# A recurrence on TensorE: high and low part of the state side by side as one 64 column operand, two sums added on VectorE, biases as a product of two rows

**Profile.** The page is one execution under the profiler, slowest core; times in us unless marked ns, Lnnn a source line. Parts: engine busy times, 40 slices in busy tenths (PEclk is TensorE's granted clock), DMA queues, the critical chain, the costliest instruction groups (busy, mean ns, idle before and its releaser), DMA issues. The chain is left out here.

```text
span 2953.6 us, 152487 instructions
## 1 busy us (share of the span) xinstructions
PE 2752.6 (93%) x64289; PEld 2501.9 (85%) x64289; DVE 1758.3 (60%) x9990; ACT 2032.7 (69%) x6705; POOL 803.9 (27%) x1371
## 2 busy tenths in 40 slices
PE   1899999999999999999999999997999999898675
PEld 0799999999999999999999999995888888788332
DVE  7455555555555555555555555557777778788015
ACT  5677777777777777777777777774877888454000
POOL 3222222222222222222222222222221121232241
PEclk9999999999999999999999999998999999999677
DMA  7000000000000000000000000001100110111687
GB/s 273 4 5 5 5 5 5 5 5 5 5 5 5 5 5 5 5 5 5 5 5 4 5 5 5 5 5 47 37 30 37 37 37 16 43 40 51 226 267 307
DMA packets 63693, 115.84 MB, mean 39 GB/s; under 512 B 24768, under 2 KB 29696, under 8 KB 62880
## 3 DMA queue, kind: packets, MB, share of 16 engines
q1 hardware_dynamic: 52864, 90.18, 8.8%
q0 software_dynamic: 6624, 9.71, 0.9%
q10 hardware_dynamic: 3520, 6.20, 0.6%
HBM read 79.31 MB, written 25.30 MB: 35 GB/s over the span
## 5 line engine op out<-in xcount | busy, mean ns | idle before, releaser
L507 DVE CUSTOM_DVE_ANT_1 h_parts<-ps_ta,h_parts 128x64 f16<-128x64 f32 x1024 | 230.1, 225 | 658.7 <-ACT ps_ta L427 657.2
L425 ACT ACTIVATE h_parts<-ps_ha,z_undo 128x64 f16<-128x64 f32 x1024 | 318.5, 311 | 318.0 <-PE ps_ha L347 281.3
L347 PE MATMUL ps_ha<-h_parts,w_hi 128*128 128x32 f16 x8192 | 519.7, 177 | 0.2
L347 PE MATMUL ps_ha<-h_parts,w_lo 128*128 128x32 f16 x8192 | 514.9, 176 | 0.0
L347 PE MATMUL ps_hb<-h_parts,w_lo 128*128 128x32 f16 x8192 | 514.8, 176 | 0.0
L347 PE MATMUL ps_hb<-h_parts,w_hi 128*128 128x32 f16 x8192 | 514.6, 176 | 0.0
L347 PEld LDWEIGHTS ps_ha<-h_parts,w_hi 128*128 128x128 f16 x8192 | 395.2, 96 | 62.7 <-issue 52.3
L347 PE MATMUL ps_ha<-h_parts,w_hi_s 128*128 128x32 f16 x8192 | 368.3, 176 | 0.0
L347 PE MATMUL ps_hb<-h_parts,w_hi_s 128*128 128x32 f16 x8192 | 359.7, 176 | 0.0
L347 PEld LDWEIGHTS ps_hb<-h_parts,w_hi 128*128 128x128 f16 x8192 | 350.0, 96 | 0.0
L347 PEld LDWEIGHTS ps_ha<-h_parts,w_lo 128*128 128x128 f16 x8192 | 350.0, 96 | 0.0
(11 more groups left out here) (285 smaller groups left out, 7898.4 us busy)
## 6 DMA issues: line engine op xcount, KB each, us to landing
w<-in_w SPq DMA_DIRECT2D x32, 1024.0 KB, 8.2
r_b<-s_ln SPq DMA_DIRECT2D x32, 512.0 KB, 3.6
out_y<-x_sb SPq DMA_DIRECT2D x32, 512.0 KB, 14.5
x_sb<-in_x SPq DMA_DIRECT2D x7, 2048.0 KB, 23.6
s_wn<-wn POOLq DMA_DIRECT2D x16, 512.0 KB, 3.0
sm<-rows SPq DMA_DIRECT2D x384, 1.0 KB, 2.1
wn_c<-s_wn ACTq DMA_DIRECT2D x11, 512.0 KB, 8.9
wn_c<-s_wn SPq DMA_DIRECT2D x5, 512.0 KB, 8.4
```

What stands on the lines that cost most here:

```text
L347: ins = nc.tensor.matmul(ps_h[half][i][:, p, m % 2, s // 2, :], w[:, k, m * 128:(m + 1) * 128], hx[q][:, k, r, :], start=False, stop=last, ...
L425: nc.scalar.activation(h_hi[p][:, 2 * half:2 * half + 2, s, :], z, ACT.Tanh, scale=z_undo[:, 0:1]).then_inc(hi_ready[half], 1)
L507: nc.vector.tensor_tensor_reduce(h_lo[p][:, 2 * half:2 * half + 2, s, :], h[half][:], h_hi[p][:, 2 * half:2 * half + 2, s, :], H_SCALE, -3 ...
```

**Timings so far.**

| | before |
|---|---|
| median of 3 runs | 2966.62 us (2961.81 to 2968.17) |
| profiled execution: time, span | 2955.57 us, 2953.6 us |
| TensorE matmul busy | 2752.6 us (93%) |
| VectorE busy | 1758.3 us (60%) |
| ScalarE busy | 2032.7 us (69%) |
| GpSimd busy | 803.9 us (27%) |
| TensorE busy in 200 to 1000 us | 799.95 of 800 us, granted clock 1.00 |

**Task.**

```python
inp = tanhshrink(einsum('blc,ic->bli', seq, w_in) + b_in)     # 256 values
xgate = einsum('bli,hi->blh', inp, w_ih) + b_ih + b_hh        # 512 values
def step(h, xg):
    h_new = tanh(xg + h @ w_hh.T)
    return (h_new, h_new)
_, hs = lax.scan(step, h0, transpose(xgate))
out = einsum('blh,oh->blo', outputs, w_out) + b_out           # 128 values
...                                                           # attention and experts follow, unchanged
```

**Change tried.** The four products of `w_hi` with the high part and `w_hi_s` (that is `w_hi` divided by the low part's scale) with the low part become one product of `w_hi` with both parts side by side, 64 columns, into two PSUM regions of 32 columns; the product of `w_lo` with the high part goes into the first of the two. So a step has 32 matmuls, 16 of 32 columns and 16 of 64. VectorE adds the two regions into an SBUF tile (`z_sum`), ScalarE takes tanh of that in f32, then scales it into the f16 high part, and VectorE forms the low part with another operation than before. The PSUM tile is indexed by half and by half block (four steps), and is filled anew for each half block: the bias comes as a product of two f16 bias rows with a constant, and starts the accumulation. The copies of the biases by ScalarE are gone. Two elementwise operations per block (`xlo`, `ysq`) go from VectorE to GpSimd, and several pieces of side work move to other steps of the block.

```diff
             def pe_block(pe, g, p, ahead1=True, ahead2=True, behind=True):
...
-                    pe.wait_ge(hi_ready[0], g * T + s + 1)
-                    for half in range(2):
-                        mm(half, first_ks, w_hi, h_hi)
-                        mm(half, first_ks, w_lo, h_hi)
-                    pe.wait_ge(hi_ready[1], g * T + s + 1)
-                    mm(0, last_ks, w_hi, h_hi)
-                    mm(0, last_ks, w_lo, h_hi)
-                    pe.wait_ge(lo_ready[0], g * T + s + 1)
-                    mm(0, first_ks, w_hi_s, h_lo)
-                    pe.wait_ge(lo_ready[1], g * T + s + 1)
-                    mm(0, last_ks, w_hi_s, h_lo, last=True)
-                    mm(1, last_ks, w_hi, h_hi)
-                    mm(1, last_ks, w_lo, h_hi)
-                    mm(1, first_ks, w_hi_s, h_lo)
-                    mm(1, last_ks, w_hi_s, h_lo, last=True)
+                    def low(k, half):
+                        for m in range(2):
+                            nc.tensor.matmul(ps_h[half][s // 4][:, m, s % 4, 0, :],
+                                             w_lo[:, k, (2 * half + m) * 128:(2 * half + m + 1) * 128],
+                                             h_parts[:, q, 0, k, r, :], start=False, stop=False, skip_group_check=True)
+                    def high(k, half):
+                        for m in range(2):
+                            ins = nc.tensor.matmul(ps_h[half][s // 4][:, m, s % 4, :, :],
+                                                   w_hi[:, k, (2 * half + m) * 128:(2 * half + m + 1) * 128],
+                                                   h_parts[:, q, :, k, r, :], start=False, stop=(k == KH - 1),
+                                                   skip_group_check=True)
+                        if k == KH - 1:
+                            ins.then_inc(psum_ready[half], 1)
+                    pe.wait_ge(hi_ready[0], g * T + s + 1)
+                    for k in (0, 1):
+                        low(k, 0)
+                        low(k, 1)
+                    pe.wait_ge(lo_ready[0], g * T + s + 1)
+                    for k in (0, 1):
+                        high(k, 0)
+                        high(k, 1)
+                    pe.wait_ge(hi_ready[1], g * T + s + 1)
+                    for k in (2, 3):
+                        low(k, 0)
+                        low(k, 1)
+                    pe.wait_ge(lo_ready[1], g * T + s + 1)
+                    for half in range(2):
+                        high(2, half)
+                        high(3, half)
...
             def act_block(act, g, p, ahead1=True, ahead2=True, ahead3=True, behind=True):
                 for s in range(T):
                     for half in range(2):
-                        act.wait_ge(psum_ready[half], g * T + s + 1)
-                        z = ps_h[half][s % 2][:, p, :, s // 2, :]
-                        nc.scalar.activation(h_hi[p][:, 2 * half:2 * half + 2, s, :], z, ACT.Tanh,
-                                             scale=z_undo[:, 0:1]).then_inc(hi_ready[half], 1)
-                        nc.scalar.activation(h[half][:], z, ACT.Tanh, scale=z_undo[:, 0:1]
+                        act.wait_ge(zs_ready[half], g * T + s + 1)
+                        nc.scalar.activation(h[half][:], z_sum[half][:], ACT.Tanh, scale=z_undo[:, 0:1]
                                              ).then_inc(h_ready[half], 1)
-                    if s in (0, 1, 3, 4) and ahead1:
-                        act_seed(act, 1 - p, (0, 1, 3, 4).index(s))
+                    for half in range(2):
+                        act.wait_ge(h_ready[half], g * T + s + 1)
+                        nc.scalar.mul(h_hi[p][:, 2 * half:2 * half + 2, s, :], h[half][:], H_SCALE
+                                      ).then_inc(hi_ready[half], 1)
...
             def dve_block(dve, g, p, ahead1=True, ahead2=True, behind=True, behind2=True, behind3=True):
                 for s in range(T):
                     for half in range(2):
-                        dve.wait_ge(h_ready[half], g * T + s + 1)
-                        dve.wait_ge(hi_ready[half], g * T + s + 2)
-                        nc.vector.tensor_tensor_reduce(h_lo[p][:, 2 * half:2 * half + 2, s, :], h[half][:],
-                                                       h_hi[p][:, 2 * half:2 * half + 2, s, :], H_SCALE, -3.0e38,
-                                                       ALU.subtract, ALU.max, none[:, half:half + 1]).then_inc(lo_ready[half], 1)
+                        dve.wait_ge(psum_ready[half], g * T + s + 1)
+                        nc.vector.tensor_reduce(z_sum[half][:], ps_h[half][s // 4][:, :, s % 4, :, :]
+                                                .rearrange("q m a b -> q m b a"), AX_X, ALU.add
+                                                ).then_inc(zs_ready[half], 1)
                     if behind3:
                         dve_decay(dve, g - 3, 1 - p, s)
...
+                    for half in range(2):
+                        dve.wait_ge(hi_ready[half], g * T + s + 2)
+                        nc.vector.scalar_tensor_tensor(h_lo[p][:, 2 * half:2 * half + 2, s, :], h[half][:], H_SCALE,
+                                                       h_hi[p][:, 2 * half:2 * half + 2, s, :], ALU.mult, ALU.subtract
+                                                       ).then_inc(lo_ready[half], 1)
                     if behind3:
                         dve_reset(dve, g - 3, s)
...
             def pe_xgate(...)
+                    out = ps_h[half][part][:, m, :, 0, :]
+                    nc.tensor.matmul(out, b_parts[:, cols], b_ones[:], start=(m == 0), stop=False, skip_group_check=True)
```

More of the change, by code:

```diff
@@ L43 @@
 BN_MAX = 182.0
-H_SCALE = 2.0 ** 12
+H_SCALE = 2.0 ** 7
+B_SCALE = 2.0 ** 13
 NEG = -1.0e30
@@ L105, in rnn_layer @@
         b_g = st.sb("b_g", [128, KH])
+        b_row = st.sb("b_row", [1, 2, RH])
+        b_split = st.sb("b_split", [1, 2, RH], F16)
+        b_parts = st.sb("b_parts", [2, RH], F16)
+        b_ones = st.sb("b_ones", [2, Q], F16)
         stat_w = st.sb("stat_w", [C, 2, 32])
@@ L109, in rnn_layer @@
         mean_w = st.sb("mean_w", [C, C])
[L111 to L112 removed]
+        w_abs = st.sb("w_abs", [128, 4, 7])
+        w_scale = st.sb("w_scale", [128, 2, 7])
         s_z = st.sb("s_z", [128, 1])
@@ L122, in rnn_layer @@
         xn_lo = st.sb("xn_lo", [C, T, B], F16)
-        s_fit = st.sb("s_fit", [128, 2])
+        s_fit = st.sb("s_fit", [128, 3])
         s_all = st.sb("s_all", [128, 1])
+        s_w = st.sb("s_w", [128, 1])
+        s_b = st.sb("s_b", [128, 1])
+        y_undo = st.sb("y_undo", [128, 1])
         s_in = st.sb("s_in", [128, 1])
         z_undo = st.sb("z_undo", [128, 1])
-        b_seed = st.sb("b_seed", [128, KH])
-        b_tile = st.sb("b_tile", [128, KH, T // 2, B])
-        none = st.sb("none", [128, 2])
+        z_sum = [st.sb(f"z_sum{half}", [128, 2, B]) for half in range(2)]
+        h = [st.sb(f"h_full{half}", [128, 2, B]) for half in range(2)]
         b_out = st.sb("b_out", [C, 1])
@@ L179, in rnn_layer @@
         memp = st.sb("memp", [B, T])
-        ps_h = [[st.ps(f"ps_h{s}{i}", [128, 2, 2, T // 2, B]) for i in range(2)] for s in "ab"]
-        h = [st.ps(f"ps_t{s}", [128, 2, B]) for s in "ab"]
+        ps_h = [[st.ps(f"ps_h{s}{i}", [128, 2, T // 2, 2, B]) for i in range(2)] for s in "ab"]
+        ps_g = st.ps("ps_g", [128, 2, 2, B])
         ps_z = st.ps("ps_z", [128, KI, T * B])
         ps_y = st.ps("ps_y", [128, 512])
-        ps_w = [ps_h[0][i][:].rearrange("q g m t b -> q (g m t b)") for i in range(2)]
+        ps_w = [ps_h[0][i][:].rearrange("q m t a b -> q (m t a b)") for i in range(2)]
         loaded = st.sem("rnn_loaded")
@@ L217, in rnn_layer @@
         bits_set = st.sem("bits_set")
-        seed_ready = st.sem("seed_ready")
+        zs_ready = [st.sem(f"zs_ready_{s}") for s in "ab"]
+        row_step = st.sem("row_step")
+        bias_split = st.sem("bias_split")
+        bias_ready = st.sem("bias_ready")
         lo_ready = [st.sem(f"lo_ready_{s}") for s in "ab"]
@@ L247, in rnn_layer @@
         mem_ready = st.sem("mem_ready")
[L249 to L252, removed]
+        NLOADS = 16
+        CONSTS = 7
+        SPLITS = 4
         def tokens(g):
@@ L299, in pe_inproj, with pe_xgate @@
                 last.then_inc(z_ready, 1)
-            def pe_xgate(pe, g, p, n):
-                half, odd = GATES[n]
-                if n == 0:
+            def pe_xgate(pe, g, p, part, half):
+                if part == 0 and half == 0:
                     pe.wait_ge(ilo_ready, g + 1)
-                pe.wait_ge(seed_ready, 4 * g + n + 1)
-                for m in (2 * half, 2 * half + 1):
+                steps = slice(part * (T // 2) * B, (part + 1) * (T // 2) * B)
+                for m in range(2):
+                    cols = slice((2 * half + m) * 128, (2 * half + m + 1) * 128)
+                    out = ps_h[half][part][:, m, :, 0, :]
```

(99 more changed lines are left out.)

38 lines of the change are left out of this document (14 added, 24 removed).

**After the run.** Change in run time: +12.1%.

| | before | after |
|---|---|---|
| median (lowest to highest) | 2964.22 us (2955.35 to 2968.17, 4 runs) | 3319.85 us (3310.78 to 3329.56, 4 runs) |
| ratio, 95% interval | | 1.121 [1.119, 1.124] |
| span of the profiled execution | 2953.6 us | 3309.0 us |
| TensorE / VectorE / ScalarE / GpSimd busy | 2752.6 / 1758.3 / 2032.7 / 803.9 us | 2845.8 / 2151.3 / 1830.6 / 942.7 us |

The account below looks back on a forecast made before the run. The prediction took the state's round trip to bound the kernel: about 2.05 us a step, 0.19 us more, 1024 times, is 195 us; 2967 + 195 = 3162, say 3160 us, with a range of 2990 to 3300.

Parts of the forecast that it names:

- The round trip sets the pace, not TensorE: In the recurrence: the state's lengthened round trip replaces TensorE as what sets the step, about 2.05 us a step.
- The way back to TensorE, 1.15 us: From the end of half a's sums through VectorE's additions, ScalarE's tanh and scaling to TensorE: together 1.15 us.
- TensorE's own part of the round trip, 0.9 us: Eight matmuls, about 0.05 us wait for the low part, 20 more: 0.7 us in all, then 0.15 until the last result.
- The work left to ScalarE and VectorE fits beside the chain: In each step, the remaining work of these two engines was to fit beside the round trip; no size was given.
- The saving on TensorE: In each step, 16 fewer matmuls were to take some 0.35 to 0.4 us off.
- Side work fits into TensorE's gap: In each step, side work was to fit into TensorE's gap of over a microsecond.
- The way to the other side: Additions of 0.25 us, ScalarE's small SBUF operations ending after 0.2: chain 1.8 us, near 2900 us; faster by over 0.2%: chance 0.12.
- the scaling stands behind both tanh: On ScalarE, scaling into the high part waits for both tanh: 0.2 us to issue the second, 0.3 for the scaling.

**Why the prediction was right in direction and too small in size.**

The main cause of the loss is the addition on VectorE, which the change puts into the state's round trip: from TensorE's products through VectorE and ScalarE back to TensorE. With it taken out (tanh straight from PSUM, the low product's sum unused) the kernel took 2992 us instead of 3320: 328 of the 356 us. Some 79 of the 328 are two steps of each block in which the low part was stretched beside GpSimd, which that run did not show; the other 240 or so are the chain itself.

**The round trip sets the pace, not TensorE: right.** The forecast was that the chain from products through VectorE and ScalarE back to the products becomes longer than TensorE's work. TensorE was busy 999.91 of 1000 us before and 888.58 after. It waited for ScalarE's high part in every second step; in the others gate products filled the wait.

**The way back to TensorE, 1.15 us: right in size, in part by luck.** It was put together from 0.04 to VectorE, 0.53 for both sums, 0.04 to ScalarE, 0.2 and 0.3 for the second tanh and the scaling, and 0.06 to TensorE, which add up to 1.17. The trace has 1002.15 to 1003.30, 1.15 us, but by other parts: the first sum (0.29 us) leads to two tanh that start 0.25 us apart and then a scaling of 0.24; the second sum is hidden beside the first tanh.

**TensorE's own part of the round trip, 0.9 us: a term that failed, too small.** It took 0.99 us. The 28 matmuls were taken at 25 ns each; those of 64 columns follow each other by 0.028 to 0.030 us, and the last of them ends 0.19 us after its start, not 0.15. So the common step was 2.13 us and not 2.05: 0.08 x 1024 = 82 us.

**"The work left to ScalarE and VectorE fits beside the chain": the step that failed.** It fits in time, but not in where it reads. The change also moved the f32 state from PSUM to SBUF, so the low part reads two SBUF operands, and beside a large GpSimd operation it takes up to 0.84 us for both halves where it takes 0.37 alone. That lengthens two steps of each block by 0.13 and 0.49 us: 0.62 x 128 = 79 us. With the f32 state back in PSUM the kernel took 3198 us, 122 us less: the 79, and about 0.036 us a step, as the scaling from PSUM takes 0.20 us instead of 0.24. The prediction did not look at operands at all. 3160 + 82 + 79 = 3321 us, against 3320 measured; with only one of the two terms put right it would be about 3240.

**The saving on TensorE: right, and it was spent.** Sixteen matmuls fewer were to take 0.35 to 0.4 us of TensorE's work off a step. With the 64 column products taken apart again the step grew from 2.13 to 2.39 us and the kernel to 3530. So side by side saves 0.25 us of the chain in a step, and the addition costs 0.39 (2.13 against 1.74 without it, in steps without gates).

**Side work fits into TensorE's gap: right, but with nothing to spare.** In a step with gates the last gate product starts 0.06 us ahead of the next step's first product. Without the addition, the four steps of a block with gates took 2.06 us and the others 1.74. With the bias products gone as well (biases left out) all but one took 1.74 us, and the kernel 2871 us, 0.969 [0.966, 0.972] of before. The biases used to be copied by ScalarE beside TensorE; as products they stand in TensorE's queue. That part of the saving is given back there was not foreseen. In this order of the work even a free addition would not have made the change faster: 2992 us against 2955.

**The way to the other side**, additions of 0.25 us and short operations of ScalarE from SBUF, did not come: an addition took 0.29 us, a tanh from SBUF 0.34.

**That the scaling stands behind both tanh** explains little by itself: with the high part made by its own tanh straight from the sum, the kernel took 3273 us, 46 us less, since TensorE then waits for the low part.

**That the loss came from moving two elementwise operations to GpSimd** fell: with them back on VectorE the common step stayed at 2.13 us, and the kernel took 3424 us, 104 us more. GpSimd's other work then met the low part head on, and after that, in 58 of 127 blocks, TensorE's granted clock fell to 0.50 for the products that followed, which makes up the larger part of the 104 us. What the other moves of side work do by themselves was not tried; they help to decide which GpSimd operation the low part meets.

**What to carry to other kernels.**

In a recurrence, count matmuls only as far as TensorE sets the step; fold products together and the round trip is next, and an operation put between the products and the state counts in full there (here one addition of 0.29 us cost 0.39 us in each step that TensorE did not limit). Side work that is hidden on one engine can stop being free when it moves to the engine whose queue holds the critical work, as the biases did here (0.32 us in each step with gates, once the addition was gone). When a tile on the critical path moves from PSUM to SBUF, look at what GpSimd reads at that moment.

**What the runs showed of the hardware.**

**VectorE beside GpSimd.** In the kernel before, in one stretch, the low part with one operand in PSUM (L507) keeps its 0.23 us beside GpSimd, while a product of two SBUF operands (L477) takes 0.85 us (0.42 us on average over the run):

```profile
1011.69 0.84 POOL L532 TENSOR_TENSOR w_stage<-x_sb,scale_cb 128x256 f32<-128x256 f32 x1
1011.88 0.23 DVE L507 CUSTOM_DVE_ANT_1 h_parts<-ps_ta,h_parts 128x64 f16<-128x64 f32 x1 [0.50 <-ACT ps_ta L427]
...
1012.61 0.74 POOL L535 TENSOR_TENSOR xn<-w_stage,shift_cb 128x256 f32<-128x256 f32 x1
1012.77 0.85 DVE L477 TENSOR_TENSOR w_stage<-w_stage 128x256 f32<-128x256 f32 x1 [0.20 <-issue]
```

The Trainium skill, "SBUF — State Buffer", section "Who interferes with whom", says that a VectorE instruction with two SBUF inputs contends with a GpSimd instruction that reads SBUF, and one with at most one SBUF input, outside the 2-port modes, does not. Both halves of that agree with these rows, and with the run that put the state back in PSUM, where no low part took longer than 0.227 us against up to 0.712 with the state in SBUF.

**The clock.** With the two elementwise operations back on VectorE, TensorE stood idle in one step of each block for 0.47 and then 0.70 us, with eight short matmuls between. In 58 of 127 blocks the granted clock then fell from 1.00 (2.4 GHz) to 0.50 (1.2 GHz), and in one of them the next step took 3.06 us instead of 2.13. In the other 69, after the same waits, it stayed at 1.00 and the next step took 2.14. In the changed kernel, where no wait of TensorE's matmuls from 1000 to 2000 us was longer than 0.5 us, it stayed at 1.00. What decides between the two is open.

**A product of two rows.** In the kernel without the addition a bias product, two rows deep, started at 1006.81, 0.15 us after the gate product ahead of it, and the next gate product at 1006.97, 0.16 us later; gate products follow one another by 0.056. So the bias product takes some 0.25 us of TensorE's queue. That it is the depth of two that costs, and not the change of operands, was not tried.
